# Attention weights transposed on the host by pairs of heads and split from SBUF; query projection in steps of five

## What was changed

The host gives wq, wk and wv as one 128 x 1024 block for each pair of heads, already transposed. The TensorE transposes of the weights and their six PSUM bank uses a pass go. ScalarE copies a whole weight (128 x 1024) from SBUF to the high part, VectorE subtracts it from the same SBUF block. The splits of the key, query and value weights stand in steps 4, 5 and 7 of the second half, the last as its last piece. The query projection runs in fives instead of sixes and ends at step 11 instead of 9; the queries' norms ("n", 0) move from step 10 of the first half to step 0 of the second; the query angles wait chunk by chunk.

```diff
-        K_PLAN = [[("p", 0, 0, 0, 6)], [("p", 0, 0, 6, 12)], [("p", 0, 0, 12, 18)], [("p", 0, 0, 18, MM)],
-                  [("p", 0, 1, 0, 6)], [("p", 0, 1, 6, 12)], [("p", 0, 1, 12, 18)], [("p", 0, 1, 18, MM)],
-                  [("p", 0, 2, 0, 12)], [("p", 0, 2, 12, MM), ("w", 1, 0)],
-                  [("w", 1, 1), ("n", 0)], [("w", 2, 0), ("w", 2, 1)]]
-        Q_PLAN = [[("p", 1, 0, 0, 12)],
+        K_PLAN = [[("p", 0, 0, 0, 5)], [("p", 0, 0, 5, 10)], [("p", 0, 0, 10, 15)], [("p", 0, 0, 15, 20)],
+                  [("p", 0, 0, 20, MM)],
+                  [("p", 0, 1, 0, 5)], [("p", 0, 1, 5, 10)], [("p", 0, 1, 10, 15)], [("p", 0, 1, 15, 20)],
+                  [("p", 0, 1, 20, MM)], [("p", 0, 2, 0, 12)], [("p", 0, 2, 12, MM)]]
+        Q_PLAN = [[("p", 1, 0, 0, 12), ("n", 0)],
                   [("p", 1, 0, 12, MM)],
                   [("p", 1, 1, 0, MM)],
                   [("p", 1, 2, 0, MM), ("o", 0)],
-                  [("n", 1), ("p", 2, 0, 0, MM)],
-                  [("p", 2, 1, 0, 12), ("o", 1)],
-                  [("p", 2, 1, 12, MM), ("v", 0), ("w", 0, 0)],
-                  [("p", 2, 2, 0, MM), ("v", 1), ("w", 0, 1), ("v", 2), ("o", 2)]]
+                  [("n", 1), ("p", 2, 0, 0, MM), ("w", 1)],
+                  [("p", 2, 1, 0, 12), ("o", 1), ("w", 0)],
+                  [("p", 2, 1, 12, MM), ("v", 0)],
+                  [("p", 2, 2, 0, MM), ("v", 1), ("v", 2), ("o", 2), ("w", 2)]]
...
+            def w_high(j, m, again=False):
+                raw_ready(act, j, m, again)
+                nc.scalar.activation(wt[:, m, 0, :, :].rearrange("p k n -> p (k n)"), w_raw[:, m, :], ACT.Copy
+                                     ).then_inc(s_whi[m], 1)
...
+            def w_low(j, m, again=False):
+                dve.wait_ge(s_whi[m], (2 if again else 1) if j is None else j + AHEAD[m] + 1)
+                nc.vector.tensor_tensor(wt[:, m, 1, :, :].rearrange("p k n -> p (k n)"), w_raw[:, m, :],
+                                        wt[:, m, 0, :, :].rearrange("p k n -> p (k n)").bitcast(F32), ALU.subtract
+                                        ).then_inc(s_wlo[m], 1)
...
-                if kind == "w":
-                    m, b = piece[1:]
-                    if b == 0:
-                        pe.wait_ge(s_raw[m], 16 if j is None else j * 16 + 32)
-                    for k in range(4):
-                        ins = nc.tensor.transpose(bank[:, k * P:(k + 1) * P],
-                                                  w_raw[:, m, (4 * b + k) * P:(4 * b + k + 1) * P], ident[:, :])
-                    ins.then_inc(s_gen, 1)
...
                 def angles(c, h):
                     o, size = chunk(c)
+                    pe.wait_ge(s_lo[0], j * 3 + 3 + c + 1)
...
-                pe.wait_ge(s_lo[0], j * 3 + 6)
...
+    def by_pair(w):
+        return w.reshape(D // P, P, KD, P).transpose(0, 3, 2, 1).reshape(D // P, P, D)
```

More of the change, by code:

```diff
@@ L553, in attention_stage @@
         s_fea = sem("a_fea")
-        s_whi = sem("a_w_high")
-        s_wlo = sem("a_w_low")
+        s_whi = [sem(f"a_w_high{m}") for m in range(3)]
+        s_wlo = [sem(f"a_w_low{m}") for m in range(3)]
         s_hi = [sem("a_q_high"), sem("a_k_high")]
@@ L598, in attention_stage @@
                   [("p", 1, 2, 0, MM), ("o", 0)],
-                  [("n", 1), ("p", 2, 0, 0, MM)],
-                  [("p", 2, 1, 0, 12), ("o", 1)],
-                  [("p", 2, 1, 12, MM), ("v", 0), ("w", 0, 0)],
-                  [("p", 2, 2, 0, MM), ("v", 1), ("w", 0, 1), ("v", 2), ("o", 2)]]
-        START = [("w", 1, 0), ("w", 1, 1), ("w", 2, 0), ("w", 2, 1), ("w", 0, 0), ("w", 0, 1),
-                 ("p", 1, 0, 0, MM), ("p", 1, 1, 0, MM), ("p", 1, 2, 0, MM), ("n", 1),
+                  [("n", 1), ("p", 2, 0, 0, MM), ("w", 1)],
+                  [("p", 2, 1, 0, 12), ("o", 1), ("w", 0)],
+                  [("p", 2, 1, 12, MM), ("v", 0)],
+                  [("p", 2, 2, 0, MM), ("v", 1), ("v", 2), ("o", 2), ("w", 2)]]
+        START = [("p", 1, 0, 0, MM), ("p", 1, 1, 0, MM), ("p", 1, 2, 0, MM), ("n", 1),
                  ("p", 2, 0, 0, MM), ("p", 2, 1, 0, MM), ("p", 2, 2, 0, MM), ("v", 0), ("v", 1), ("v", 2)]
@@ L610, in readers @@
             for piece in pieces:
-                if piece[0] == "w":
-                    found.append((s_wlo, 6, (4, 0, 2)[piece[1]] + piece[2]))
-                elif piece[0] == "p" and piece[4] == MM:
+                if piece[0] == "p" and piece[4] == MM:
                     found.append((s_vt, 3, piece[2]) if piece[1] == 2 else (s_lo[piece[1]], 3, piece[2]))
@@ L619, in readers, with raw_ready @@
             return found
+        AHEAD = (1, 2, 2)
+        def raw_ready(eng, j, m, again=False):
+            eng.wait_ge(s_raw[m], (32 if again else 16) if j is None else j * 16 + (AHEAD[m] + 1) * 16)
+            g, g0 = use(("p", m, 2, 0, MM))
+            if j is not None:
+                eng.wait_ge(s_gen, j * NG + NS + g + 1)
+            elif again:
+                eng.wait_ge(s_gen, g0 + 1)
         READ = readers(piece for step in K_PLAN + Q_PLAN for piece in step)
@@ L640, in use @@
         def use(piece):
-            key = {"w": lambda: (s_wlo, (4, 0, 2)[piece[1]] + piece[2]),
-                   "p": lambda: (s_vt, piece[2]) if piece[1] == 2 else (s_lo[piece[1]], piece[2]),
+            key = {"p": lambda: (s_vt, piece[2]) if piece[1] == 2 else (s_lo[piece[1]], piece[2]),
                    "v": lambda: (s_vs, piece[1]), "o": lambda: (s_ot, piece[1])}[piece[0]]()
@@ L667, in _ @@
             for m in (1, 2, 0):
-                sp.dma_start(w_raw[:, m, :], (wq, wk, wv)[m][0:P, :]).then_inc(s_raw[m], 16)
+                sp.dma_start(w_raw[:, m, :], (wq, wk, wv)[m][0]).then_inc(s_raw[m], 16)
             sp.dma_start(rf_in[:, :, 0, :], rf.rearrange("(m p) d -> p m d", p=P)).then_inc(s_rf, 16)
@@ L674, in _ @@
                 sp.dma_start(x_in[t % 3], xt_scr[t, :, :]).then_inc(s_x[t % 3], 16)
-            sp.wait_ge(s_gen, 6)
             for m in (1, 2, 0):
-                sp.dma_start(w_raw[:, m, :], (wq, wk, wv)[m][P:2 * P, :]).then_inc(s_raw[m], 16)
-            with sp.Fori(0, JP) as j:
[L679 to L683, removed]
+                sp.wait_ge(s_wlo[m], 1)
+                sp.dma_start(w_raw[:, m, :], (wq, wk, wv)[m][1]).then_inc(s_raw[m], 16)
+            for m in (1, 2):
+                sp.wait_ge(s_wlo[m], 2)
+                sp.dma_start(w_raw[:, m, :], (wq, wk, wv)[m][2]).then_inc(s_raw[m], 16)
+            with sp.Fori(0, JP) as j:
+                for m in (1, 0, 2):
+                    nxt = sp.snap((j + AHEAD[m] + 1) % JP)
+                    sp.wait_ge(s_wlo[m], j + AHEAD[m] + 1)
+                    sp.dma_start(w_raw[:, m, :].rearrange("p (a n) -> p a n", a=1),
+                                 (wq, wk, wv)[m][bass.ds(nxt, 1), :, :].rearrange("a p n -> p a n")
+                                 ).then_inc(s_raw[m], 16)
                 sp.wait_ge(s_ot, j * 3 + 6)
@@ L686, in _ @@
             for m in range(3):
-                sp.wait_ge(s_raw[m], 16 * (JP + 2))
+                sp.wait_ge(s_raw[m], 16 * (JP + 1 + AHEAD[m]))
             sp.wait_ge(s_st, 16 * (JP + 1))
@@ L727, in read @@
                 elif kind == "w":
-                    m, b = piece[1:]
-                    bank = filled(act, j, piece)
-                    nc.scalar.activation(wt[:, m, 0, 4 * b:4 * b + 4, :],
-                                         bank[:, :].rearrange("p (k n) -> p k n", k=4), ACT.Copy).then_inc(s_whi, 1)
+                    w_high(j, piece[1])
                 elif kind == "p" and piece[4] == MM:
@@ L748, in read @@
                     nc.scalar.activation(ot[:, o:o + size], bank[:, 0:size], ACT.Copy).then_inc(s_ot, 1)
-            for n in range(6):
-                read(None, START[n])
+            for m in (1, 2, 0):
+                w_high(None, m)
             act.wait_ge(s_bd, 1)
@@ L757, in _ @@
                                      ACT.Copy).then_inc(s_xh, 1)
-            for piece in START[6:]:
+            for piece in START:
                 read(None, piece)
+            for m in (1, 2):
+                w_high(None, m, again=True)
             with act.Fori(0, JP) as j:
@@ L807, in read @@
                 if kind == "w":
[L808 to L815, removed]
+                    w_low(j, piece[1])
                 elif kind == "p" and piece[4] == MM and piece[1] < 2:
@@ L852, in read @@
                                             vh[:, t0:t0 + nt, :, 0:DH].bitcast(F32), ALU.subtract).then_inc(s_vl, 1)
-            for piece in START[:6]:
-                read(None, piece)
+            for m in (1, 2, 0):
+                w_low(None, m)
             dve.wait_ge(s_cst, 9)
@@ L869, in _ @@
                                         xa[:, 0, :, t * TR:(t + 1) * TR].bitcast(F32), ALU.subtract).then_inc(s_xl, 1)
-            for piece in START[6:]:
+            for piece in START:
                 read(None, piece)
+            for m in (1, 2):
```

(22 more changed lines are left out.)

## The program it belongs to

```python
def _phi(x, rf, m):
    norms_sq = jnp.sum(x * x, axis=-1, keepdims=True)
    proj = jnp.einsum('bhtd,md->bhtm', x, rf)
    scale = jnp.exp(-norms_sq * 0.5) / math.sqrt(m)
    return jnp.concatenate([jnp.cos(proj), jnp.sin(proj)], axis=-1) * scale

def heads(w):
    return (x @ w.T).reshape(B, T, H, Dh).transpose(0, 2, 1, 3)
Q, K, V = (heads(wq), heads(wk), heads(wv))
Qf = _phi(Q, rf, m)
Kf = _phi(K, rf, m)
KV = jnp.einsum('bhnd,bhnv->bhdv', Kf, V)
QKV = jnp.einsum('bhnd,bhdv->bhnv', Qf, KV)
K_sum = jnp.sum(Kf, axis=2)
Z = jnp.maximum(jnp.einsum('bhnd,bhd->bhn', Qf, K_sum)[..., None], 1e-06)
out = (QKV / Z).transpose(0, 2, 1, 3).reshape(B, T, D)
```

## Baseline

| | before |
|---|---|
| median of 3 runs | 1723.28 us (1723.13 to 1723.98) |
| profiled execution, its own time | 1721.55 us |
| its span | 1719.8 us |
| TensorE busy | 1444.4 us (84%) |
| VectorE busy | 1004.1 us (58%) |
| ScalarE busy | 732.4 us (43%) |
| mean granted TensorE clock | 0.934 of full speed |
| window 622 to 725 us, one pass long: TensorE, VectorE, ScalarE busy | 98.91, 58.52, 55.80 us of 103 |

### One profiled run, no edit

How to read it: one execution, slowest core, us unless ns; L and a number is a source line. 1 busy time by engine, 2 the same in 40 slices (tenths; PEclk the granted TensorE clock), 3 DMA queues, 4 the chain that set the end, 5 groups by cost and what they waited for, 6 DMA issues and landing times. The chain is left out here.

```text
span 1719.8 us, 29476 instructions
## 1 busy us (share of the span) xinstructions
PE 1444.4 (84%) x9824; PEld 1180.9 (69%) x9825; DVE 1004.1 (58%) x1994; ACT 732.4 (43%) x1161; POOL 142.5 (8%) x248
## 2 busy tenths in 40 slices
PE   1887888849999999999999999999859960799994
PEld 1676766637796978879697796878748750666662
DVE  4776766644637375473755638465376647455553
ACT  2323232234646555564565646555320004254453
POOL 3343433400000000000000000000000000000000
PEclk9999899979999999999999999999979985899997
DMA  4212222160000000000000001000164444112221
GB/s 129 79 58 83 66 62 83 59 210 1 26 10 31 11 27 24 27 24 0 27 24 27 24 0 38 13 27 24 41 187 145 144 137 188 66 65 77 77 77 48
DMA packets 48899, 106.16 MB, mean 62 GB/s; under 512 B 15138, under 2 KB 29388, under 8 KB 48485
## 3 DMA queue, kind: packets, MB, share of 16 engines
q1 hardware_dynamic: 48868, 105.79, 18.9%
HBM read 73.93 MB, written 31.85 MB: 62 GB/s over the span
## 5 line engine op out<-in xcount | busy, mean ns | idle before, releaser
L1003 PE MATMUL a_psg<-a_x,a_wt 128*128 128x500 f32 (+1 forms) x1872 | 400.8, 365 | 14.5 <-DVE a_x L868 12.4
L1003 PEld LDWEIGHTS a_psg<-a_x,a_wt 128*128 128x128 f32 x1872 | 322.9, 196 | 73.6 <-issue 17.4
L879 DVE SCALAR_TENSOR_TENSOR a_r<-a_u,a_psf 125x512 f32<-125x512 f32 (+2 forms) x176 | 110.6, 628 | 184.5 <-ACT a_u L765 184.3
L367 DVE TENSOR_SCALAR n_ohs<-n_iotas,n_edget 125x1256 bf16<-125x1256 int16 x236 | 130.3, 552 | 66.4 <-issue 51.5
L765 ACT ACTIVATE a_u<-a_psf,a_cround 125x512 f32<-125x512 f32 (+2 forms) x176 | 112.7, 645 | 120.7 <-PE a_psf L1071 104.1
L1085 PEld LDWEIGHTS a_psa<-a_kv,a_qf 128*125 128x125 f32 x1280 | 145.3, 189 | 1.9
L1085 PE MATMUL a_psa<-a_kv,a_qf 128*125 128x65 f32 x1280 | 145.1, 271 | 0.0
L454 PE MATMUL n_psa<-n_ohd,n_ohs 125*128 125x75 bf16 x2320 | 108.0, 208 | 34.9 <-DVE n_ohd L370 31.1
L454 PEld LDWEIGHTS n_psa<-n_ohd,n_ohs 125*128 125x128 bf16 x2320 | 95.6, 104 | 42.3 <-DVE n_ohd L370 40.4
L1333 PE MATMUL o_pso<-o_wt,o_oh 128*125 128x512 f32 x480 | 116.9, 403 | 4.1 <-DVE o_oh L1262 4.1
L274 ACT ACTIVATE n_sums<-n_psa 125x375 f32<-125x375 f32 x100 | 43.0, 482 | 179.5 <-PE n_psa L460 176.3
(11 more groups left out here) (264 smaller groups left out, 2246.5 us busy)
## 6 DMA issues: line engine op xcount, KB each, us to landing
f_araw<-at_scr SPq DMA_DIRECT2D x12, 610.4 KB
at_scr<-n_at SPq DMA_DIRECT2D x50, 122.1 KB
n_xin<-in_x_dram SPq DMA_DIRECT2D x12, 500.0 KB
o_of<-o_scr SPq DMA_DIRECT2D x12, 500.0 KB, 15.1
o_x<-in_x_dram SPq DMA_DIRECT2D x12, 500.0 KB
f_xin<-x_scr SPq DMA_DIRECT2D x12, 500.0 KB
a_wraw<-in_wk_dram SPq DMA_DIRECT2D x10, 512.0 KB, 3.6
a_wraw<-in_wv_dram SPq DMA_DIRECT2D x10, 512.0 KB, 3.6
```

The lines of the kernel that those rows point to most:

```text
L367: nc.vector.tensor_scalar(oh_s[par][:, h, :], iota_s[:, :], edge_t[:, 0, bass.ds(c, 1)], None, ALU.is_equal)
L879: nc.vector.scalar_tensor_tensor(out=r, in0=u, scalar=ROUND, in1=fea[UNIT[n] % 3][0:rows, 0:size], op0=ALU.subtract, op1=ALU.subtract).the ...
L1003: ins = nc.tensor.matmul(bank[:, 0:size], wt[:, m, pw, k, :], xa[:, px, k, o:o + size], start=(n == 0), stop=(n == MM - 1))
```

## Expected

The prediction took TensorE to set the time of the passes: 2.8 us won less 1.5 us of waiting is 1.3 us a pass, 10 us in eight passes, plus up to 2 us in the prologue, giving 1712.5 us, range 1704 to 1720.

## Timing with the edit

New time over old: 1.0064, so slower.

| | before | changed |
|---|---|---|
| median of 4 runs each | 1723.63 us (1723.13 to 1725.15) | 1734.86 us (1733.27 to 1736.90) |
| ratio to before, 95% interval | | 1.0064 (1.0047 to 1.0082) |
| profiled execution, its own time | 1721.55 us | 1736.90 us |
| its span | 1719.8 us | 1735.1 us |
| mean granted TensorE clock | 0.934 | 0.915 |

What follows compares the result with a forecast made beforehand.

Steps and rivals of the forecast that it cites:

- TensorE sets the time of a pass, and the weight transposes lie on its path (2.8 us a pass): In the attention passes: TensorE busy 98.91 of 103 us; removing 24 weight transposes a pass counts as 2.8 us in the sum.
- ScalarE's copy of the value weights, last in the pass, delays the first key features by 1.0 to 1.2 us, and the wait grows further as TensorE comes earlier (1.5 us a pass given back): At the start of a pass: the late 1024-wide copy and TensorE's earlier arrival were to add 1.5 us of waiting.
- The sum: Over the passes: 2.8 us won less 1.5 us of waiting is 1.3 us a pass, 10 us in eight passes.
- The norms only move.: In the passes: the norms were claimed only to change place, with no gain or loss entered for them.
- The prologue gives up to 2 us: Ahead of the first pass: transposes go, but loads of x still bound it and two more splits stand there; up to 2 us.
- The way to the other side: First half bound by ScalarE and VectorE, norms' table loads delaying query products: 3.5 us more waiting a pass, 1729 us; slower 0.09.

## Looking back

### Why the prediction was wrong

The forecast was 1712.5 us (1704 to 1720), faster; measured were 1734.86 us against 1723.63. The main cause of the slowdown is TensorE's clock: in the eight attention passes it ran at half clock (1.2 GHz) for 71.7 us instead of 37.5, in spells of 3.4 us, because the change nearly doubled TensorE's wait for the first key features of a pass, from 1.64 to 3.08 us, and moved the queries' norms, which stream few columns, into a dense stretch. Filling that wait with twelve useless matmuls a pass, which made a pass no shorter at full clock, brought the kernel from 1734.86 to 1717.04 us. A smaller part, 4.6 us in the traces, is a later end of the attention stage.

Point by point:

- **TensorE sets the time of a pass, and the weight transposes lie on its path (2.8 us a pass).** Right. At full clock a pass fell from 101.4 to 100.1 us with the new waits in it.
- **ScalarE's copy of the value weights, last in the pass, delays the first key features by 1.0 to 1.2 us, and the wait grows further as TensorE comes earlier (1.5 us a pass given back).** Right. The copy took 1.05 us, the wait grew from 1.64 to 3.08 us, and TensorE's idle time in a middle pass from 4.1 to 5.4 us, 1.3 more. The forecast net of 1.3 us a pass is what the traces show at full clock, 9 us in the eight passes.
- **The sum.** This step failed. It priced both terms at the clock of the kernel before, but for a few tenths for transposes that stood in a slow spell. The traces show 34 us more at half clock: five spells behind the longer wait, where the kernel before had none in the last seven passes, three more behind the queries' norms and two more behind the keys' norms. At 1.6 us for a spell of 3.4 us that is 16 us, which turns -9 into the +7.4 us measured over the passes (829.4 to 836.8).
- **"The norms only move."** This was the second half of the same mistake. The queries' norms are twenty matmuls of 2 columns, 2.24 us. At step 10 of the first half they stood in a place where TensorE would have waited; in step 0 of the second half they stand in a dense stream, beside eight 65-column transposes. With that one move made in the kernel before, it took 1752.79 us: 2.07 us of wait opened in each pass, and the half clock rose from 37.5 to 64.8 us. In the changed kernel that wait is smaller, since two more projection steps fill it (1.05 us), but the spells behind the norms are there, in 5 passes of 8 instead of 2. The trace of the kernel before had the price in it: its keys' norms, twenty such matmuls in the dense second half, are followed by a spell in all eight passes.
- **The prologue gives up to 2 us.** About right: from the end of the first stage, ahead of the attention, to the first pass 65.9 us before and 64.4 after, though single traces scatter about as much (62.7 to 65.3 us in five others with the changed prologue, 64.2 in one other with the old one).
- **The stage's end** was left out of the sum. The last store waits in SyncE's order behind the split of the value weights and a reload that nobody uses (issued 4.0 instead of 0.6 us after the last pass), and the next stage starts 9.5 instead of 4.9 us after it: 4.6 us.
- **The way to the other side** was named as a first half bound by ScalarE and VectorE, with 3.5 us more waiting a pass. The waiting didn't grow so; the loss came through the clock.

Added up: -1.5 (prologue), +7.4 (passes) and +4.6 (end) are +10.5 us, against 11.2 measured in the medians. The two profiled executions differ by 15.3 us. Of this 4.1 us lie in the first stage, which the change doesn't touch; its end scattered from 341.5 to 347.7 us over the eight traces, so it isn't put down to the change.

That the clock falls behind stretches with little work and not under a denser load is shown from three sides. With the split of the value weights put earlier in the last step, which breaks the 3.1 us wait into 1.0 and 1.5 us, the kernel takes 1717.68 us with 51.2 us at half clock. With the queries' norms also put ahead of the key projection it takes 1710.24 us, with 27.3 us at half clock and still no transposes in the stream. And the filled wait does it without any shorter path: the half clock falls from 71.7 to 41.0 us with 96 matmuls more. The Trainium skill, in "TensorE: Matmul & The Clock Gate" (Part 1: The HAM clock gate), says that "the default state is throttled, and activity releases the throttle"; by that rule fewer matmuls in the same stretch can cost time, and the filled wait agrees, 17.8 us faster with more work.

What stays open is why the same norms draw a spell in one pass and not in the next. The norms put ahead of the key projection gained nothing clear of the scatter while the wait of 3.1 us was open (1732.33 us, a spell behind them in all eight passes), and with that wait filled only one pass had such a spell (1713.58 us). What TensorE does at the start of a pass therefore bears on the spells behind the norms some 35 us later; by what rule is open. The changed kernel with its queries' norms left in the first half was not built, so how much of the loss is the norms' alone isn't shown. How much of the 4.6 us at the end a store ahead of the reload would win was not tried either.

### What to carry to other kernels

When work is taken from a TensorE-bound loop, look at what is left between the dense stretches: a wait that grows from 1.6 to 3.1 us, or a run of matmuls of 2 columns moved into a dense stretch, can cost more in clock than the removed work gave. Price a change once at full clock and once with a further slow spell per pass, and compare the granted clock of the same stretch in both traces before looking for waits. A small piece that seems only to be moved may have been filling a wait; and the last piece of a loop, and what is queued behind it, is paid for again at the end of the stage.

### What the runs showed of the hardware

- Matmuls with no use made a kernel faster: 96 of 512 columns (twelve in each pass) took it from 1734.86 to 1717.04 us, since the matmuls behind them no longer ran at half clock.
- The fall of the granted clock and the slow matmuls coincide. In the changed kernel the clock is 0.50 from 630.8 to 634.2 us, and the matmul that starts at 630.78 us is the first slow one; in the kernel before with its norms late it falls at 560.30 us, and the first slow matmul starts at 560.29 us.
- What came before the falls: the wait of 3.08 us at the start of a pass in the changed kernel was followed by a spell in five of seven passes (0.2 to 1.4 us behind its end), the wait of 2.07 us in the kernel before with its norms late in three of eight (0.8 to 1.0 us behind its end), and two waits of 1.0 and 1.5 us with sixteen matmuls between them, with the value split put earlier, in none of seven.
- Falls came without a wait too: twenty matmuls of 128x125 by 2 columns in a dense stream (the keys' norms) were followed by a spell in all eight passes of the kernel before. No run took them out. The queries' norms, moved into such a stream in the kernel before, were followed by one in seven passes of eight.
